# GpSimd's gathers tied to the other engines by extra semaphore waits, in both sweeps of a two-layer graph network

### Which function is being tuned?

```python
h = relu(layernorm(x))                                   # layer 1
neigh = segment_sum(h[src], dst)
x = x + relu(relu(((1 + eps) * h + neigh) @ W1 + b1) @ W2 + b2)
h = relu(layernorm(x))                                   # layer 2
g = layernorm(h) * gamma + beta
t = gelu(concatenate([g[src], edge_attr]) @ Wt + bt)
attn = sum((t @ Wk + bk) * (g[dst] @ Wq + bq)) * edge_weight / sqrt(128)
a = segment_softmax(attn, dst)
x = x + h + gelu(segment_sum(a * (t @ Wv + bv), dst))
```

### What was edited?

In the first sweep the 16 gathers of a chunk go out in four groups of four. Ahead of the first group GpSimd waits until VectorE has added the sums of the chunk two before (`added`), ahead of the last group until TensorE has summed the chunk one before (`sums_ready`). In the second sweep the gathers go out in eight pairs, each behind a wait on TensorE's progress: for chunk c on events of TensorE's work on chunk c-1, on the sums of chunk c-3 (`t_used`), and for the last pair on the first product of chunk c itself. `wait_alone` with a computed value issues two waits, one of them on a semaphore that is already set. Nothing is computed differently.

```diff
@@ first sweep, GpSimd @@
                             hold(gp, g, held, f.c - 1)
-                            gather_chunk(gp, idx[f.k], a["x"] if f.at is not None and f.at < RAW else h0, hs[f.k], gathered[f.k],
-                                         cols=range(AHEAD if f.at == 1 else 0, COLS))
+                            for first in range(0, COLS, COLS // QUADS):
+                                if first == 0 and (f.at is None or f.at > RAW):
+                                    wait_alone(gp, w["tables"], added, BPC * (f.c - 1))
+                                if first == COLS - COLS // QUADS and (f.at is None or f.at > RAW):
+                                    wait_alone(gp, w["tables"], sums_ready, f.c)
+                                gather_chunk(gp, idx[f.k], a["x"] if f.at is not None and f.at < RAW else h0, hs[f.k], gathered[f.k],
+                                             cols=range(max(first, AHEAD if f.at == 1 else 0), first + COLS // QUADS))
@@ second sweep, GpSimd @@
+                    def not_ahead(c, pair):
+
+                        sem, value = ((s["pre_ps"], QUADS * c + 2), (s["sc_q"], QUADS * c + 1), (s["sc_q"], QUADS * c + 2),
+                                      (s["pre_ps"], QUADS * c + 4), (s["sc_q"], QUADS * c + 4),
+                                      (s["t_used"], PARTS * (c - 2) + 2), (s["t_used"], PARTS * (c - 2) + 4),
+                                      (s["pre_ps"], QUADS * (c + 1) + 1))[pair]
+                        wait_alone(gp, w["tables"], sem, value)
+
...
                             hold(gp, g, held, f.c)
-                            for q in range(QUADS):
-                                gather_chunk(gp, g["idx0"] if f.at == 0 else idx[f.j], arow, t[f.k], gathered[f.k][q],
-                                             cols=range(4 * q, 4 * q + 4))
+                            for pair in range(COLS // 2):
+                                if f.at != 0:
+                                    not_ahead(f.c - 1, pair)
+                                gather_chunk(gp, g["idx0"] if f.at == 0 else idx[f.j], arow, t[f.k], gathered[f.k][pair // 2],
+                                             cols=range(2 * pair, 2 * pair + 2))
```

### What does the profiler show before the change?

One profiled execution on the slowest core, in us unless ns is written; L12 is line 12 of the kernel. 1 busy time (PEld: TensorE's weight loads), 2 busy tenths in 40 slices (PEclk: granted clock), 3 DMA queues, 4 the chain that ended last, 5 costly groups with the idle time before them and its releaser, 6 DMA issues. The chain is left out here.

```text
span 4527.4 us, 76317 instructions
## 1 busy us (share of the span) xinstructions
PE 3460.7 (76%) x19048; PEld 2690.9 (59%) x19049; DVE 2017.7 (45%) x7650; ACT 1607.4 (36%) x3258; POOL 3096.5 (68%) x3340
## 2 busy tenths in 40 slices
PE   1468777777777777775888888888888888888887
PEld 1356555555555555553666666666666666666666
DVE  5333433333333333333555555555545545555544
ACT  5433322222222222223433343343343343343343
POOL 7467777777777777774766666666666666666662
PEclk5555555555555555555999999999999999999998
DMA  5223333223222322323444334344343444344442
GB/s 159 66 71 83 81 80 80 77 78 80 75 80 75 80 77 77 80 76 79 123 117 120 111 116 115 110 122 120 112 116 116 117 116 120 111 116 117 116 116 67
DMA packets 390325, 446.85 MB, mean 99 GB/s; under 512 B 111896, under 2 KB 314862, under 8 KB 390256
## 3 DMA queue, kind: packets, MB, share of 16 engines
q0 software_dynamic: 100352, 205.72, 17.8%
q1 hardware_dynamic: 276940, 233.83, 17.3%
q10 hardware_dynamic: 12964, 6.53, 0.5%
HBM read 387.58 MB, written 58.21 MB: 98 GB/s over the span
## 5 line engine op out<-in xcount | busy, mean ns | idle before, releaser
L513 POOL DMA_INDIRECT attention_t<-source_rows,attention_idx x1552 | 1536.7, 990 | 493.4 <-issue 493.4
L513 POOL DMA_INDIRECT gin_hs<-h_rows,gin_idx x1472 | 1412.1, 959 | 435.8 <-issue 435.2
L671 PE MATMUL gin_sums<-gin_hot,gin_hs 128*128 128x40 f32 x3136 | 672.6, 407 | 268.9 <-DMA gin_hs<-h_rows,gin_idx 153.0
L671 PEld LDWEIGHTS gin_sums<-gin_hot,gin_hs 128*128 128x128 f32 x3136 | 660.1, 325 | 345.3 <-issue 334.8
L1203 ACT ACTIVATE attention_tT<-attention_pre_ps 128x512 f32<-128x512 f32 x392 | 234.2, 598 | 1218.6 <-PE attention_pre_ps L1093 1218.6
L1093 PE MATMUL attention_pre_ps<-attention_evT,attention_w_edge 128*128 128x512 f32 x784 | 467.0, 682 | 2.6 <-DMA attention_evT<-in_edge_attr_cols 2.6
L895 DVE TENSOR_TENSOR acc<-acc,gin_sums 128x40 f32 x784 | 154.3, 197 | 622.7 <-PE gin_sums L671 523.3
L1116 PE MATMUL attention_sc_q<-attention_qw,attention_tT 128*128 x3136 | 416.8, 277 | 0.0
L1116 PEld LDWEIGHTS attention_sc_q<-attention_qw,attention_tT 128*128 128x128 f32 x3136 | 398.0, 199 | 0.0
L1348 DVE TENSOR_TENSOR attention_masked<-attention_masked,attention_row_bank 128x80 f32<-128x80 f32 x784 | 126.4, 230 | 597.9 <-PE attention_row_bank L1138 597.4
L1150 PE MATMUL attention_sum_ps<-attention_e_hot,attention_t 128*128 128x96 f32 x3136 | 392.2, 286 | 0.0
(11 more groups left out here) (181 smaller groups left out, 5078.6 us busy)
## 6 DMA issues: line engine op xcount, KB each, us to landing
attention_evT<-in_edge_attr_cols SPq DMA_DIRECT2D x196, 512.0 KB, 3.9
attention_t<-source_rows,attention_idx POOLq DMA_INDIRECT x1552, 2.6
gin_hs<-h_rows,gin_idx POOLq DMA_INDIRECT x1472
attention_qw<-qk_cols SPq DMA_DIRECT2D x98, 160.0 KB
attention_cw<-qk_bias_cols SPq DMA_DIRECT2D x98, 132.0 KB
attention_fade<-fades SPq DMA_DIRECT2D x98, 132.0 KB
gin_x<-in_x SPq DMA_DIRECT2D x98, 128.0 KB
residual_rows<-gin_r SPq DMA_DIRECT2D x98, 128.0 KB, 1.9
```

Of the source, the lines that this page charges most:

```text
L513: gp.indirect_dma_start(out=out[:, k, :], out_offset=None, in_=rows[:, :], compute_op=op, in_offset=bass.IndirectOffsetOnAxis(ap=idx[:, k: ...
L671: mm = pe.matmul(sums[j][:, b * WIN:(b + 1) * WIN], hs[bk.k][:, k, :], hot[j][:, k, :], start=(k % SUB == 0), stop=(k % SUB == SUB - 1))
```

### How long did it take before?

| | |
|---|---|
| median of three runs | 4533.55 us (4525.75 to 4537.97) |
| profiled execution: time, span | 4529.12 us, 4527.4 us |
| TensorE busy | 3460.7 us (76%) |
| GpSimd busy | 3096.5 us (68%) |
| VectorE busy | 2017.7 us (45%) |
| ScalarE busy | 1607.4 us (36%) |
| mean granted TensorE clock, 300 to 2100 us / 2400 to 4400 us | 0.53 / 0.93 |

### Faster or slower?

New time over old: 1.0138, so slower.

| | before | after |
|---|---|---|
| median | 4533.05 us (6 runs) | 4596.15 us (6 runs, 4588.91 to 4602.62) |
| ratio after / before | | 1.0138, 95% interval 1.0124 to 1.0153 |
| profiled execution, span | 4527.4 us | 4590.2 us |

What follows compares the result with a forecast made beforehand. The prediction took GpSimd to set the pace in the first sweep, TensorE and VectorE's chain to it in the second. It summed 4533.55 + 5 (first sweep) + 5 (second sweep) to about 4543 us, range 4495 to 4600.

Steps and rivals of the forecast that it cites:

- the 10 us of the sum: Whole kernel: 5 us of extra instructions in the first sweep plus 5 us of met transfers in the second.
- First sweep: the events of the new waits are past when GpSimd comes to them: First sweep, chunk's edge: new waits find events past; extra instructions cost 0 to 0.15 us a chunk, 5 us over 91 chunks.
- Second sweep: the last gathers still land some 5 us before TensorE wants them: Second sweep: last gathers land near 3037.7, TensorE wants them at 3043.2; five microseconds left, so TensorE shouldn't wait.
- The step of 23.3 us: Second sweep: length of one step, in which GpSimd has about 3 us to spare.
- Second sweep: the gathers now meet the load of the residual rows: Second sweep, end of the step: gathers always run beside the residual rows; 0.05 us a step, 5 us in all.
- The rival, 4587 us: Both sweeps: residual rows held up 0.4 us in 98 steps (39 us), first-sweep waits 14 us; slower by over 0.3%: 0.38.

### Why was the prediction right in its range and wrong in its largest cause?

The main cause of the loss is the head start of the first sweep. There GpSimd sets the pace with 20.2 us a chunk, and in the kernel before it fills its four buffers during the first chunks, when TensorE's sums come only every 33 us. The new wait for the sums of the chunk two before held one gather for 69 us there. Of the 44 us lost there 38 were still missing at the end of the sweep: with the first sweep's waits alone the kernel took 4586.3 us against 4537.8, 1.04% more. With the same waits for events one chunk older it lost 0.66%, two chunks older 0.16%.

- *The range.* 4596.15 us lies in 4495 to 4600, at its edge, and the likeliest time given was 4543 us. The rise of 63 us was six times as large as the 10 us of the sum, so that the range held was luck: none of its terms had the main loss in it.
- *First sweep: the events of the new waits are past when GpSimd comes to them, so only 5 us of instructions are lost.* Here the prediction failed. The step is read at 1300 us and is true there: between 660 and 2000 us both kernels sum 66 chunks. It was carried to the beginning, where it is false, since GpSimd there is more than one chunk ahead of the sums. The term stands at 38 to 44 us by the traces. The instructions themselves, priced up to 0.15 us a chunk, don't show: the lag of GpSimd in the first sweep didn't grow from its 44 us over the 88 chunks that follow, and eight such waits a chunk in the second sweep, all for past events, changed the time by 0.03% (-0.08% to 0.14%).
- *Second sweep: the last gathers still land some 5 us before TensorE wants them.* Right: TensorE's waits there name no gathered rows. It waits for VectorE, 3.02 us a step after and 2.81 before. The step of 23.3 us, taken from a single one, is 24.3 us on the mean, so there was more room than the prediction counted.
- *Second sweep: the gathers now meet the load of the residual rows, 0.05 us a step, 5 us in all.* They do meet it, and the size was off. VectorE waits 0.15 us longer a step for those rows, and the whole step takes 0.27 us longer. With the eight waits of the second sweep alone the kernel lost 0.39%, 19 us; with the fifth pair of gathers, and so the three behind it, held until the load was nearly through, it lost 0.09% (-0.02% to 0.21%). "DMA: Bandwidth & Descriptors" of the Trainium skill, section "Issuing engines are not separate DMA queues", says that transfers started by GpSimd, ScalarE and SyncE interleave on the same 16 DMA engines. The means of the traces fit that: the load issued by SyncE took 3.52 us with GpSimd's pair beside it in nearly every step and 3.36 us with the pair held back. But counted step by step in the kernels that lack these waits or have them for past events (410 steps), it took 3.31, 3.37 and 3.30 us with none, one and two of them begun in its first 2 us, so that this is the way the time is lost isn't shown.
- *The rival, 4587 us: the residual rows held up by 0.4 us a step and 14 us of wait instructions.* It came near the time by luck, by two sizes that were both too large: the rows came 0.15 us later, the wait instructions cost nothing measurable, and the head start, the main loss, isn't in it.

What would have found it: the timeline of the same wait at 190 to 260 us. Before the change, GpSimd's markers there sit waiting for the sums of the chunk four before (12.79 and 12.87 us of idle), so all four buffers were full; a wait for the chunk two before must bite there. Its length could be read too. The gather of chunk 7 goes out at 192.89, and the sums of chunk 5, which it would now wait for, end at 258.55, 66 us later:

```profile
251.53 7.02 PE L671 MATMUL gin_sums<-gin_hot,gin_hs 128*128 128x40 f32 x32 [14.76 <-issue]
```

What stays open: how the place of the last four pairs lengthens the step, through the load beside them or otherwise. About half of the 0.3 us a step stands in TensorE's own work, with more time at its lower clock (351 us with the second sweep's waits as in the change, 306 with the same waits for past events, over 84 steps). Whether the longer waits bring the clock down or the shifted gathers do wasn't tried, and an execution whose second sweep was unchanged had 324 us of it. Also open is a difference of 7 to 8 us between the kernel with the first sweep's waits alone (47 to 48 us slower) and the 40 us of its trace at the end of that sweep. Single executions of an unchanged second sweep differ by up to 0.2 us a step (24.27 to 24.47), 16 us over 84 steps, which can hold that much.

### What carries over to other kernels?

A wait that is always past in the steady state still costs where the engines are out of step: at the start, where a producer fills its buffers. If that producer sets the pace of the sweep, as here, a chunk of lead it loses is about a chunk of time (two chunks, 44 us, of which 38 to 40 were still missing at the end). So a new wait on the pacing engine is checked in the first few chunks, not in the middle. And the moment at which a wait lets transfers go matters for what they meet: with the gathers moved away from the start of a load that the critical chain waits for, 19 us became 3 to 4, while eight wait instructions a chunk cost nothing measurable. The wait that set that moment was not the pair's own but one two pairs ahead of it, so it is found by which waits hold in the trace, not by where they stand in the code. "Perfetto Trace Analysis" of the Trainium skill, section "Optimization Strategy", says that the most-contended engine can change over a kernel's regimes. Here it does so twice: other engines at the start, GpSimd up to 2080 us, TensorE with VectorE after.

### What did the runs show of the hardware?

Eight more waits a chunk on GpSimd, each of them two semaphore waits, all for past events, cost at most 0.07 us a chunk (the upper end of the interval, 0.14% of 4540 us, over 97 chunks), in a sweep where GpSimd had some 3 us a step to spare. A gather issues every 1.25 us (the median; 0.94 busy, 0.30 between), and the 0.30 is the same with a wait of this kind between two of them, as long as its event is past.
